# Relative attention: maxima subtracted before the turn, a new order within a slot, and shorter bias rows

## The diff under test

- The maxima are subtracted before the turn: for the first pair by GpSimd (one operation of 128x1024), for the second by VectorE (two of 128x512). The split, the turn of the maxima, its copy on ScalarE and the matmul of three rows go away.
- The order within a slot becomes: both turns, the odd task, the values, both bias rows, both scores.
- The bias rows shrink from 383 values (255 for the last tile of queries) to 256. The far value of the 128 columns to the right of the window's middle is added by VectorE with a triangular mask, four operations of 128x128 in three of four slots. `pos` is cleared also beyond column 384.
- ScalarE copies the bias rows of both pairs, VectorE none; `rp` has four buffers instead of two.

```diff
-RW = 511
+RW = 400
-    COLS, WV = 383, HEADS * 16 + 16
+    COLS, WV = 256, HEADS * 16 + 16
...
-        for pair in range(2):
-            for kind, u in (("R", n + AHEAD), ("S", n + LEAD), ("T", n)):
+        for kind, u in (("T", n), ("R", n + AHEAD), ("S", n + LEAD)):
+            for pair in range(2):
...
-                def row_parts(pair):
...
+                def shift(n):
+
+                    pool.wait_ge(max_done, 4 * n + 2)
+                    pool.tensor_tensor(t[:, n % 4, 0:2], t[:, n % 4, 0:2], bc(mx[:, n % 4, 0:2], T), ALU.subtract
+                                       ).then_inc(shifted_p, 1)
...
                 def turned(n, pair):
 
                     ps = room("T", n, pair)
-                    pe.wait_ge(max_done, 4 * n + 2 * pair + 2)
+                    if pair == 0:
+                        pe.wait_ge(shifted_p, n + 1)
+                    else:
+                        pe.wait_ge(shifted_v, 2 * n + 2)
                     for e in range(2):
                         for j in range(TILES):
-                            pe.matmul(ps[:, e, j * 128:(j + 1) * 128], t[:, n % 4, 2 * pair + e, j * 128:(j + 1) * 128],
-                                      ident[:], start=(j == 0), stop=False, is_transpose=True, skip_group_check=True)
-                    if pair == 0:
-                        pe.wait_ge(rows_ready, n // 2 + 1)
-                    for e in range(2):
-                        r = 32 * (2 * pair + e)
-                        ins = pe.matmul(ps[:, e].rearrange("p (j i) -> p j i", j=TILES), minus[r:r + 3],
-                                        mrow[r:r + 3, n // 2 % 2, n % 2].unsqueeze(1).to_broadcast([3, TILES, 128]),
-                                        start=False, stop=True, skip_group_check=True)
+                            ins = pe.transpose(ps[:, e, j * 128:(j + 1) * 128], t[:, n % 4, 2 * pair + e, j * 128:(j + 1) * 128],
+                                               ident[:])
...
                 for n in range(FIRST, LAST):
-                    if live(n + AHEAD):
-                        biases_of(n + AHEAD, 0)
-                    if live(n + LEAD):
-                        scores(n + LEAD, 0)
-                    if live(n):
-                        turned(n, 0)
-                    if n % 2 and task(n):
+                    for pair in range(2):
+                        if live(n):
+                            turned(n, pair)
+                    if task(n):
                         misc(n)
                     if live(n - BEHIND):
                         values(n - BEHIND)
-                    if live(n + AHEAD):
-                        biases_of(n + AHEAD, 1)
-                    if live(n + LEAD):
-                        scores(n + LEAD, 1)
-                    if live(n):
-                        turned(n, 1)
-                    if n % 2 == 0 and task(n):
-                        misc(n)
+                    for pair in range(2):
+                        if live(n + AHEAD):
+                            biases_of(n + AHEAD, pair)
+                    for pair in range(2):
+                        if live(n + LEAD):
+                            scores(n + LEAD, pair)
...
                 def highest(n, pair):
                     it = n % 4
                     if pair == 0:
                         v.wait_ge(pos_in[it], 16 * (n // 4 + 1))
+                        if it < TILES - 1:
+                            for g in range(4):
+                                right = pos[:, it, g, (it + 1) * 128:(it + 2) * 128]
+                                v.scalar_tensor_tensor(out=right, in0=later[:], scalar=rp[:, n % 4, g, COLS - 1:COLS],
+                                                       in1=right, op0=ALU.mult, op1=ALU.add).then_inc(far_added, 1)
...
+                def shift(n):
+
+                    for g in (2, 3):
+                        v.wait_ge(max_done, 4 * n + g + 1)
+                        v.tensor_scalar(t[:, n % 4, g], t[:, n % 4, g], mx[:, n % 4, g:g + 1], None, ALU.subtract
+                                        ).then_inc(shifted_v, 1)
+
                 for n in range(FIRST, LAST):
+                    if task(n):
+                        misc(n)
                     if live(n + LEAD):
                         highest(n + LEAD, 0)
-                    if live(n + AHEAD):
-                        take_biases(n + AHEAD)
-                    if live(n + LEAD):
                         highest(n + LEAD, 1)
-                    if n % 2 == 0 and task(n):
-                        misc(n)
+                        shift(n + LEAD)
```

More of the change, by code:

```diff
@@ L2997, in relative_attention @@
     NS = NB * SLOTS
-    AHEAD, LEAD, BEHIND = 6, 3, 1
+    AHEAD, LEAD, SHIFT, BEHIND = 6, 3, 2, 1
     FIRST, LAST = -SLOTS, NS + SLOTS
@@ L3014, in task @@
         if n % 2:
-            pair = (n + 1) // 2
-            return ("m", pair) if 0 <= pair < NS // 2 else None
+            return None
         kind, b = EVEN.get(n % SLOTS), n // SLOTS
@@ L3020, in task, with fixes @@
         return (kind, b + 1) if kind and 0 <= b + 1 < NB else None
-    def biases(it):
-        return COLS if it < TILES - 1 else 255
+    def fixes(n):
+        return n // 4 * 12 + 4 * min(n % 4, 3)
     def window(it):
@@ L3041, in relative_attention @@
         ident = st.sb("ident", [128, 128])
-        ident16 = st.sb("ident16", [128, 128], BF16)
         wq = st.sb("wq", [128, 128])
@@ L3051, in relative_attention @@
         slots = st.sb("slots", [128, 7])
[L3052 to L3056, removed]
+        wr32 = st.sb("wr32", [128, 2, COLS + 1])
+        wp = st.sb("wp", [128, 3, 2, COLS + 1], BF16)
+        wA = st.sb("wA", [128, COLS + 1], BF16)
+        wB = st.sb("wB", [128, COLS + 1], BF16)
+        wC = st.sb("wC", [128, COLS + 1], BF16)
+        later = st.sb("later", [128, 128])
         plus = st.sb("plus", [128, 128], BF16)
-        minus = st.sb("minus", [128, 128], BF16)
         xT = st.sb("xT", [128, T])
@@ L3069, in relative_attention @@
         rB = st.sb("rB", [128, 2, 4, T // 2], BF16)
-        rp = st.sb("rp", [128, 2, 4, 384])
+        rp = st.sb("rp", [128, 4, 4, COLS])
         pos = st.sb("pos", [128, TILES, 4, T])
         t = st.sb("t", [128, 4, 4, T])
[L3073 to L3076, removed]
+        mx = st.sb("mx", [128, 4, 4])
         va = st.sb("va", [128, 2, TILES, WV])
@@ L3102, in relative_attention @@
         rel_ready = st.sem("rel_ready")
-        rel_taken_a = st.sem("rel_taken_a")
-        rel_taken_v = st.sem("rel_taken_v")
+        rel_taken = st.sem("rel_taken")
         rel_stored = [st.sem(f"rel_stored{j}") for j in range(4)]
@@ L3107, in relative_attention @@
         scores_ready = st.sem("scores_ready")
+        far_added = st.sem("far_added")
         max_done = st.sem("max_done")
-        rows_split = st.sem("rows_split")
-        rows_ready = st.sem("rows_ready")
+        shifted_p = st.sem("shifted_p")
+        shifted_v = st.sem("shifted_v")
         turned_ready = st.sem("turned_ready")
@@ L3118, in relative_attention @@
         stored = st.sem("stored")
-        NCN = 11
+        NCN = 12
         def skew(ring_row, it):
@@ L3152, in _ @@
                 const(bv[:], W["A0_bv"].to_broadcast([128, 128]))
+                const(later[:], W["tri"])
                 sp.wait_ge(set_done, 1)
@@ L3155, in _ @@
                     sp.dma_start(plain_rows(j, 0, 128), pos[:, j, :, 0:128]).then_inc(cleared, 16)
+                    sp.dma_start(plain_rows(j, 128 + COLS, RW - 128 - COLS), pos[:, j, :, 0:RW - 128 - COLS]
+                                 ).then_inc(cleared, 16)
                 def load_x(b):
@@ L3188, in store_biases @@
                     it = n % 4
-                    sp.wait_ge(rel_taken_a, n + 1)
-                    sp.wait_ge(rel_taken_v, n + 1)
+                    sp.wait_ge(rel_taken, 2 * n + 2)
                     if n >= 4:
@@ L3193, in store_biases @@
                     else:
-                        sp.wait_ge(cleared, 64)
-                    sp.dma_start(plain_rows(it, 128, biases(it)), rp[:, n % 2, :, 0:biases(it)]).then_inc(rel_stored[it], 16)
+                        sp.wait_ge(cleared, 128)
+                    sp.dma_start(plain_rows(it, 128, COLS), rp[:, n % 4]).then_inc(rel_stored[it], 16)
                 def load_biases(n):
@@ L3228, in _ @@
                 pool.memset(pos[:].rearrange("p a g t -> p (a g t)"), 0.0).then_inc(set_done, 1)
-                pool.memset(mz[:].rearrange("p a k g r -> p (a k g r)"), 0.0).then_inc(ones_ready, 1)
                 pool.memset(plus[:], 1.0).then_inc(ones_ready, 1)
-                pool.memset(minus[:], -1.0).then_inc(ones_ready, 1)
                 pool.memset(rest[:], 0.0).then_inc(pool_step, 1)
@@ L3280, in lay_out @@
                                        ).then_inc((laid_k if w else laid_q)[s].sem, 16)
-                def row_parts(pair):
[L3284 to L3292, removed]
+                def shift(n):
```

(54 more changed lines are left out.)

## The computation

```python
content = jnp.einsum('bhik,bhjk->bhij', q, k) / scale
idx = jnp.arange(s)
offsets = jnp.clip(idx[None, :] - idx[:, None], -w, w) + w        # w = 128
rp = jnp.einsum('bhik,rk->bhir', q, Wr) + br
pos = jnp.take_along_axis(rp, jnp.broadcast_to(offsets, (b, h, s, s)), axis=-1)
attn = jax.nn.softmax(content + pos, axis=-1)
out = jnp.einsum('bhij,bhjk->bhik', attn, v)
```

## Where the time went without the edit

| | before |
|---|---|
| time, median of 3 runs | 5089.37 us (5070.91 to 5091.9) |
| span of the profiled execution | 5141.8 us |
| mean granted TensorE clock of the span | 0.779 |
| exponentials of this stage (one to each pair of a slot), first and last start | 427.8 and 1383.0 us |
| TensorE waits for ScalarE or VectorE, largest of them in the stage | 38.9 us (L3397 loads, for the exponential) |
| VectorE waits for the bias DMA in the stage | 38.4 us |

### One profiled run, no edit

How to read it: one execution, slowest core, us unless ns; L and a number is a source line. 1 busy time by engine, 2 the same in 40 slices (tenths; PEclk the granted TensorE clock), 3 DMA queues, 4 the chain that set the end, 5 groups by cost and what they waited for, 6 DMA issues and landing times. The chain is left out here.

```text
span 5141.8 us, 78397 instructions
## 1 busy us (share of the span) xinstructions
PE 3630.8 (71%) x26871; PEld 2271.8 (44%) x26910; DVE 2498.4 (49%) x6284; ACT 1689.8 (33%) x3293; POOL 1745.0 (34%) x2260
## 2 busy tenths in 40 slices
PE   7917999999887586389898486354535572888655
PEld 4904556666567364234343265252235350222234
DVE  4524335555543375544544365633343813777671
ACT  1703334444335121244444121232104110655411
POOL 4852112222158253433332144452026151211114
PEclk9956559988988697589999698667657655999855
DMA  4537558887644204122321302332033342111124
GB/s 146 81 78 213 162 166 244 254 241 223 193 123 51 69 11 132 43 67 53 75 54 39 84 9 90 97 88 65 0 105 63 93 96 81 56 62 60 61 81 96
DMA packets 476660, 515.10 MB, mean 100 GB/s; under 512 B 46166, under 2 KB 434076, under 8 KB 473948
## 3 DMA queue, kind: packets, MB, share of 16 engines
q1 hardware_dynamic: 397724, 432.65, 28.6%
q0 software_dynamic: 75104, 71.31, 7.7%
q10 hardware_dynamic: 3456, 6.29, 0.3%
HBM read 304.19 MB, written 236.21 MB: 105 GB/s over the span
## 5 line engine op out<-in xcount | busy, mean ns | idle before, releaser
L3489 ACT ACTIVATE a_pT<-a_psR 128x1024 f32<-128x1024 f32 x256 | 262.3, 1024 | 525.6 <-PE a_psR L3403 525.6
L3596 DVE CUSTOM_DVE_ANT_0 a_t<-a_psR,a_pos 128x512 f32<-128x512 f32 x512 | 332.3, 687 | 211.0 <-PE a_psR L3374 79.3
L1704 DVE TENSOR_REDUCE a_mx<-a_psR 128x2 f32<-128x1024 f32 x256 | 301.0, 1219 | 99.9 <-PE a_psR L1543 88.4
L3397 PE MATMUL a_psR<-a_ident,a_t 128*128 128x128 f32 x2048 | 339.2, 319 | 7.2 <-ACT a_pT L3489 6.0
L1635 ACT ACTIVATE a_pT<-a_psR 128x1024 f32<-128x1024 f32 x256 | 261.1, 1025 | 220.8 <-PE a_psR L1561 217.5
L3397 PEld LDWEIGHTS a_psR<-a_ident,a_t 128*128 128x128 f32 x2048 | 267.4, 162 | 102.0 <-issue 59.4
L3289 POOL CAST a_mz<-a_mx 128x8 bf16<-128x8 f32 x64 | 13.9, 218 | 755.1 <-DVE a_mx L3596 686.0
L4373 POOL DMA_INDIRECT X<-m_ys,m_xi x156 | 244.8, 1570 | 56.0 <-issue 44.6
L3605 DVE COPY a_rp<-a_psR 128x766 f32<-128x766 f32 (+1 forms) x128 | 113.7, 889 | 285.9 <-PE a_psR L3358 277.3
L1230 DVE TENSOR_REDUCE a_mx<-a_psR 128x1 f32<-128x512 f32 (+1 forms) x256 | 147.4, 618 | 169.2 <-PE a_psR L1012 168.6
L938 POOL TENSOR_SCALAR_AFFINE_SELECT a_pT<-a_pT 128x256 f32<-128x256 f32 (+1 forms) x192 | 104.4, 544 | 336.4 <-ACT a_pT L1117 330.6
(11 more groups left out here) (560 smaller groups left out, 9299.3 us busy)
## 6 DMA issues: line engine op xcount, KB each, us to landing
PR<-a_rp SPq DMA_DIRECT2D x96, 766.0 KB, 5.5
a_pos<-PR SPq DMA_DIRECT2D x64, 768.0 KB, 6.7
a_pos<-PR SPq DMA_DIRECT2D x64, 512.0 KB, 6.2
a_spreadi<-INV SPq DMA_DIRECT2D x32, 512.0 KB, 8.0
PR<-a_rp SPq DMA_DIRECT2D x32, 510.0 KB, 5.1
XS<-in_XS_fill_dram SPq DMA_DIRECT2D x6, 2574.0 KB, 13.4
m_xs<-XS SPq DMA_DIRECT2D x24, 528.0 KB, 5.5
r_wgu<-in_L_wgu_dram SPq DMA_DIRECT2D x64, 192.0 KB, 2.4
```

The lines of the kernel that those rows point to most:

```text
L1704: v.tensor_reduce(mx[:, u // 4 % 2, u % 4, 2 * pair:2 * pair + 2], psR[x % RING][:], AX.X, ALU.max, negate=True).then_inc(max_done, 1)
L3397: pe.matmul(ps[:, e, j * 128:(j + 1) * 128], t[:, n % 4, 2 * pair + e, j * 128:(j + 1) * 128], ident[:], start=(j == 0), stop=False, is_tr ...
L3489: a_.activation(pT[:, n % PTB, 2 * pair:2 * pair + 2], psR[ring["T", n, pair] % RING][:], ACT.Exp).then_inc(exp_done, 1)
L3596: v.tensor_tensor_reduce(out=t[:, n % 4, g], in0=psR[ring["S", n, pair] % RING][:, e], in1=pos[:, it, g], scale=1.0, scalar=-3e38, op0=ALU ...
```

## Forecast, written ahead of the run

The prediction took TensorE to bound the stage: some 125 us of its work saved, less 30 us of waits, makes 95 us and a time of 4,995 us, 8 times in 10 between 4,930 and 5,060 us.

## Timing with the edit

Run time went down by 3.4%.

| | before | after |
|---|---|---|
| time, median | 5090.55 us (5070.91 to 5091.9) | 4909.15 us (4900.41 to 4921.25) |
| ratio, with its 95% interval | | 0.9663 (0.9629 to 0.9697) |
| span of the profiled execution | 5141.8 us | 4919.6 us |
| first to last exponential of the stage | 955 us | 720 us |
| TensorE busy, granted clock in it | 927 us, 0.81 | 639 us, 0.95 |

The kernel is 3.4% faster, 181 us by the medians. All of it is in this stage: outside the two exponentials the spans have 4,187 and 4,200 us. The two traces differ by 222 us, more than the times do, because the traced execution of before took 5141.8 us, against 5070.91 to 5091.9 us of the timed ones.

What follows compares the result with a forecast made beforehand.

Steps and rivals of the forecast that it cites:

- What bounds the stage: In this stage before the change, TensorE is the limit, busy 236.6 of 243 us and 229.4 of 240 us.
- TensorE's saved work, 0.8 us a slot: On TensorE, shorter bias rows and no subtractions or turn of maxima save 0.8 us a slot near full clock.
- The single terms: TensorE's savings a slot: bias rows 0.25 us, two subtractions 0.23 each, gaps 0.17 each, turn of maxima 0.1 to 0.2.
- The clock, held at 0.8 on both sides: TensorE's mean clock near 0.8 makes the saved work 1.0 us a slot, some 125 us over 128 slots.
- What comes back, 30 us: VectorE and GpSimd almost level with TensorE in fast stretches, so TensorE waits now and then: 30 us lost.
- The way to a slower kernel: VectorE's chain leaves TensorE gaps, clock stays 0.65, slots take 8.3 us: about 5,190 us; slower by over 0.5%, chance 0.06.

## Afterwards

### Why the prediction was right in its direction and wrong in size

The main cause of the faster kernel is that TensorE, which was the limit of this stage, has less to do in it: busy time times granted clock fell from 5.9 to 6.0 us a slot (two traces of before) to 639 x 0.95 / 128 = 4.74 us. The stage went from 955 us in the one trace of before and 860 us in a second to 720 us, all else stayed. Four kernels timed on one chip show the parts. The kernel before with only the subtraction of the maxima moved was 63 us faster (4999.47 against 5062.19 us). The changed kernel with its old order within a slot was 51 us faster still (4948.75 us), for bias rows of 256 with their copies and buffers, which weren't taken apart. With the new order, and TensorE's bias products kept at 383 columns, it was another 43 us faster (4906.19 us), 156 us in all. The changed kernel itself took 4909.15 us in another set of runs, beside 5090.55 us of before; most of what is left of the 181 us is the 28 us between the two medians of before.

- **What bounds the stage: right.** TensorE was said to be the limit before, busy 97% of it, and was: a lower clock, 0.81 and not 0.92, went with 95 us more in this stage in one execution of the same program than in another, at equal work.
- **TensorE's saved work, 0.8 us a slot: mis-sized, this is the step that failed, as it gave the new order nothing.** It measured 1.1 to 1.2 us. What the prediction did price, the subtraction and turn of the maxima and the shorter bias rows, was about right: with the old order kept, TensorE had 694 x 0.96 / 128 = 5.2 us of work a slot, 0.7 us less than before, and that kernel's 4948.75 us lie within the predicted range of 4,930 to 5,060 us, as do the some 4,980 us that its ratio of 0.9782 to before makes of 5090.55 us. The other 0.5 us came with the order. It puts both pairs' bias matmuls next to each other, where four heads run side by side on four groups of 32 rows: 0.35 us a slot for all of them, against 0.66 us in the old order at the same 256 columns and 1.02 us before at 383. That is 0.3 of the 0.5 us; the rest stays open. "TensorEngine Tiling (Array Packing)" of the Trainium skill, under Key Properties, says that different tiles of the array can load weights and multiply in parallel; the timelines agree, with 0.12 us for four heads' matmuls and 0.11 us for two.
- **The single terms** of the prediction came to 1.2 us before a third was taken off for overlap with neighbouring matmuls. That this is the measured sum is chance. The maxima alone were priced at 0.9 to 1.0 us and measured 0.5 to 0.6 us (757 us at a clock of 0.91 with only their subtraction moved): one of the two subtractions already ran beside the other pair's bias matmuls, and the gap of 0.17 us ahead of each is one of the weight loads, ahead of which TensorE's matmuls show no idle time. The third taken off answered to that.
- **The clock, held at 0.8 on both sides: wrong.** It rose from 0.81 in the first trace of before (0.92 in the second) to 0.95. The long stretches at the lower level, such as 80 us at 0.50 with TensorE busy all the time, did not come in any trace in which TensorE had less work. That its work is the reason wasn't tested by itself.
- **What comes back, 30 us: the right mechanism, too small.** TensorE stood idle for 81 of the 720 us and for 28 to 31 us before, 50 us more. VectorE was busy for 5.1 us a slot, as its subtractions took 0.86 us each and not the 0.64 us that I took as the most. The new order is behind this too: it lets them fall into GpSimd's subtraction, while in the old order they took 0.59 us. With GpSimd's subtraction left out they took 0.49 us and the kernel 4874.07 us; with VectorE's additions of the far bias value left out it took 4857.86 us. VectorE and TensorE are nearly level, as predicted.
- **The way to a slower kernel** was a clock of 0.65 throughout, ending at 5,190 us. No quarter of the changed kernel's stage was under 0.92. The sum was off too: 128 slots of 8.3 us and the 4,187 us outside the stage make some 5,250 us. About 5,190 us come out only if the stage's 955 us, which belong to the traced execution of 5141.8 us, are set against the timed 5089.37 us.

An account in my terms, made after the result and so no test of it, takes 900 us at a clock of 0.87 as the typical stretch before (an estimate from two traces): 1.2 us less work at 0.87 is 176 us; the remaining 4.74 us at 0.95 in place of 0.87 another 59 us; 50 us come back as waits. That makes 185 us, and 181 were measured. The prediction had 125, nothing and 30, so 95 us, and its range ended at 4,930 us, 21 us above the time.

### What to carry to other kernels

Before pricing a matmul by its columns, look at which row groups its neighbours in program order use: putting the small products of both halves next to each other was worth 0.31 us a slot here, beside the 0.25 us at which shortening them by a third was priced. Look also at what the new order brings together on other engines: it made VectorE's subtractions 0.86 us in place of 0.59. Where TensorE is the limit, compare two traces of the same program before taking its clock into a sum, since work taken off is worth more at a low clock and the clock may not stay. And when work moves to VectorE and GpSimd together, price VectorE's in-place operations with GpSimd running beside them.

### What the runs showed of the hardware

- The granted clock was 0.50 for 80 us (530 to 610) while TensorE was busy 80.00 of 80 us. In another execution of the same program, the same 80 us had 0.71. A busy engine was not by itself enough for the higher level.
- VectorE's subtraction of 128x512 in SBUF took 0.47 us at its shortest, 0.86 us on average in the new order, where GpSimd's 1.89 us operation runs beside it, 0.59 us in the old order with the same operation, and 0.49 us without it. The maxima, which read one operand from PSUM, took 0.68 to 0.69 us with and without.
- Four heads' matmuls of 256 columns on four groups of 32 rows took 0.12 us together, two heads' 0.11 us. A subtraction on one pair's row groups and the bias matmuls on the other's started within 0.01 us of each other (902.52 and 902.53).
